# A transformer block with routed experts on one core: token rows stored per expert batch by batch, slots loaded linearly

**Trace summary.** The page is one execution under the profiler, slowest core; times in us unless marked ns, Lnnn a source line. Parts: engine busy times, 40 slices in busy tenths (PEclk is TensorE's granted clock), DMA queues, the critical chain, the costliest instruction groups (busy, mean ns, idle before and its releaser), DMA issues.

```text
span 352.0 us, 5994 instructions
## 1 busy us (share of the span) xinstructions
PE 294.3 (84%) x1874; PEld 173.6 (49%) x1890; DVE 223.6 (64%) x668; ACT 192.8 (55%) x287; POOL 163.8 (47%) x200
## 2 busy tenths in 40 slices
PE   3698899979999999999999896679999998999100
PEld 1354443335433454333332342359999987878000
DVE  7889449974898768663633179616777755566064
ACT  1264669956689977889779401024444443443050
POOL 7113225451445314632314024677777777777231
PEclk9999999987999999999999999579999999999655
DMA  4400000110010101010110010011111111121461
GB/s 106 138 1 0 23 22 0 41 43 0 22 50 28 56 20 52 22 41 20 45 48 22 0 32 1 0 45 54 54 52 51 57 47 54 55 49 57 119 203 60
DMA packets 15862, 15.72 MB, mean 45 GB/s; under 512 B 3640, under 2 KB 13176, under 8 KB 15832
## 3 DMA queue, kind: packets, MB, share of 16 engines
q1 hardware_dynamic: 11624, 9.15, 8.6%
q0 software_dynamic: 2816, 6.17, 6.0%
q10 hardware_dynamic: 1392, 0.02, 0.2%
HBM read 10.67 MB, written 4.65 MB: 44 GB/s over the span
## 4 chain that ended last, share of the span: by engine, by line
PE 53%; DVE 16%; POOL 11%; issue 8%; ACT 6%; DMA 4%; SPq 0%; DVEq 0%; ACTq 0%; POOLq 0%
PE AV L1288 14%; PE S L1275 9%; POOL yrows L591 4%; POOL xg L579 4%; ACT tanh L678 4%; PE R L1223 3%; POOL gvz L571 3%; PE R L1237 2%; PE R L1258 2%; PE S L1405 2%; PE R L1438 2%; PE AV L1422 2%; DMA xg<-h2rows,gidx 2%; DVE room L1189 2%; PE R L1422 2%
## 5 line engine op out<-in xcount | busy, mean ns | idle before, releaser
L678 ACT ACTIVATE tanh<-S 128x1024 f32<-128x1024 f32 x128 | 123.9, 1024 | 26.8 <-PE S L1275 26.0
L1288 PE MATMUL AV<-tanh,gvz 128*32 128x512 f32 x512 | 69.8, 614 | 0.0
L1275 PE MATMUL S<-QA,KA 32*128 32x512 f32 x256 | 49.3, 495 | 5.6 <-ACT tanh L678 2.5
L579 POOL DMA_INDIRECT xg<-h2rows,gidx x39 | 37.5, 961 | 15.1 <-issue 10.7
L591 POOL DMA_INDIRECT yrows<-yv,sidx x39 | 38.6, 990 | 12.5 <-issue 10.1
L707 ACT ACTIVATE tanh<-S 128x344 f32<-128x344 f32 x39 | 17.8, 457 | 48.1 <-PE S L1410 48.1
L456 POOL TENSOR_TENSOR rstd<-ve,mhalf 128x4 f32<-128x4 f32 x12 | 12.6, 1051 | 48.4 <-DVE ve L781 48.3
L1275 PEld LDWEIGHTS S<-QA,KA 32*128 32x128 f32 x256 | 20.7, 183 | 23.6 <-issue 10.7
L1172 DVE TENSOR_TENSOR tanh<-tanh,S 128x344 f32<-128x344 f32 x39 | 19.9, 510 | 16.5 <-ACT tanh L707 16.5
L1181 DVE TENSOR_REDUCE yv<-R 128x128 f32<-128x256 f32 x39 | 16.3, 418 | 15.6 <-DMA yrows<-yv,sidx 14.7
L1312 PE MATMUL AV<-warm 128*128 128x512 bf16 x102 | 25.2, 395 | 0.4 <-issue 0.2
(11 more groups left out here) (200 smaller groups left out, 639.7 us busy)
## 6 DMA issues: line engine op xcount, KB each, us to landing
wraw<-in_L_ffn_Wg SPq DMA_DIRECT2D x8, 172.0 KB
wraw<-in_L_ffn_Wu SPq DMA_DIRECT2D x8, 172.0 KB
xin<-in_L_attn_x SPq DMA_DIRECT2D x4, 256.0 KB, 3.4
h2rows<-h POOLq DMA_DIRECT2D x4, 256.0 KB, 2.8
wraw<-in_L_ffn_Wd SPq DMA_DIRECT2D x8, 128.0 KB
room<-yrows SPq DMA_DIRECT2D x4, 256.0 KB, 4.5
gvz<-yrows SPq DMA_DIRECT2D x4, 256.0 KB, 5.5
out_x<-xin SPq DMA_DIRECT2D x4, 256.0 KB, 2.1
```

The source lines that it names most:

```text
L579: pool.indirect_dma_start(xg[:, j % XRING], None, h2rows, bass.IndirectOffsetOnAxis(ap=gidx[:, j:j + 1], axis=0)).then_inc(gathered[j % XR ...
L678: a.activation(tanh[:, n % 4], S[:, pr], ACT.Tanh, bias=-THRESHOLD * SHARPNESS, scale=SHARPNESS).then_inc(tanh_ready, 1)
L1275: last = mm(S[:, pr, u], KA[r0:r0 + 32, i, kt * P:(kt + 1) * P], QA[r0:r0 + 32, i, :], start=True, stop=True)
L1288: last = mm(AV[32 * lane:32 * lane + 32, :], gvz[:, kt, i, lane], tanh[:, n % 4, lane % 2], start=s == 0, stop=s == STEPS - 1)
```

**Old kernel.**

| what | value |
|---|---|
| time, median of 3 | 355.71 us |
| profiled execution, its own time | 353.73 us |
| its span | 352.0 us |
| mean granted TensorE clock | 0.938 of full |
| PE busy | 294.3 us (84%) |
| VectorE busy | 223.6 us (64%) |
| ScalarE busy | 192.8 us (55%) |
| GpSimd busy | 163.8 us (47%) |
| DMA | 15.72 MB, 45 GB/s on average |

**Reference program.**

```python
x = x + ga * attention(layernorm(x) * (1 + ca) + sa)      # 16 heads of 8; tanh scores, gates, no softmax
h = layernorm(x) * (1 + cb) + sb
logits = h @ Ws + bs                                      # 2048 tokens x 8 experts
topk_w, topk_idx = top_k(logits, 2); topk_w = softmax(topk_w)
y_e = (silu(h @ Wg[e]) * (h @ Wu[e])) @ Wd[e]             # Wg, Wu 128x344, Wd 344x128
x = x + gb * sum over the two chosen e of topk_w * y_e
```

**Change tried.** Each token row is stored twice, once for each of its two experts, into a DRAM region of that expert; the row carries the number of the row of the result and its weight in two columns behind the 128 values. The place in the region is the rank of the row in its expert, which is known batch by batch, so each batch's rows are stored when its choice is made: by 8 indirect DMAs of 128 rows. A slot is then a run of 128 rows of a region, and SyncE loads it with a plain DMA from an address in a table. The table is made in two parts: 17 slots that hold only full tiles of the first three batches run first, and in their midst, after given slots, stand the residual, layernorm, logits and choice of the last batch; the other 22 slots follow from a second table. Rows at the end of a region are filled with pad rows, whose results go to unused places. The weight is applied in the slot's multiplication on VectorE and no longer in the final sum. The results are laid out so that four tokens of one partition stand together. The rings grow from 10 to 15 (loaded rows) and from 4 to 13 (results). While the first 17 slots run, the down product has one PSUM bank instead of two. The dummy matmuls between attention and slots are gone. In the diff the order is constants, SyncE, GpSimd, VectorE, TensorE.

```diff
+    EARLY = -(-(TOP * (NT - TT) * P - E * (P - 1)) // P)
+    LATE = SLOTS - EARLY
+    CAP = NT * P + P
+    ROW = D + 4
+    UNUSED = E - 1
+    XRING = 15
+    YRING = 13
     STEPS = QUADS * TT
...
+    RANK_STEPS = (13, 13, 13, 11)
+    TURN_W_STEPS = (14, 14, 14, 12)
+    LAST_X1, LAST_CENTER, LAST_NORM, LAST_TURN, LAST_LOGIT, LAST_RANK = 1, 2, 3, 5, 7, 9
...
+        h2x = sb("h2x", [P, TOP, TT, ROW])
+        h2 = h2x[:, 0, :, 0:D]
...
-        xg = sb("xg", [P, XRING, D])
-        yv = sb("yv", [P, YRING, D])
+        xg = qkT[:].bitcast(F32).rearrange("p h a t -> p (h a t)")[:, 0:XRING * ROW].rearrange(
+            "p (i c) -> p i c", c=ROW)
+        yv = proj[:].rearrange("p t c -> p (t c)")[:, 0:YRING * D].rearrange("p (i d) -> p i d", d=D)
...
+        def y_bank(m):
+            return 1 if m < EARLY else m % 2
...
+            def load(j):
+                if j >= XRING:
+                    sp.wait_ge(turn_done, j - XRING + 1)
+                    sp.wait_ge(hid_ready, j - XRING + 1)
+                    sp.wait_ge(scattered[(j - XRING) % YRING], 16 * ((j - XRING) // YRING + 1))
+                row = nc.sync.value_load(xaddr[0:1, j:j + 1], min_val=0, max_val=(E * CAP + UNUSED * P) - P)
+                sp.dma_start(xg[:, j % XRING], xrows[bass.ds(row, P)]).then_inc(gathered[j % XRING], 16)
+            sp.wait_ge(table_ready, 1)
+            for b in range(B - 1):
+                sp.wait_ge(x_stored[b], 16 * TOP * TT)
+            for j in range(EARLY):
+                load(j)
+            sp.wait_ge(pads_ready, 2)
+            sp.wait_ge(paddr_ready, 1)
+            for e in range(E):
+                row = nc.sync.value_load(paddr[0:1, e:e + 1], min_val=0, max_val=E * CAP - P)
+                sp.dma_start(xrows[bass.ds(row, P)], pads[:, e]).then_inc(pads_stored, 16)
+            sp.wait_ge(table_ready, 2)
+            sp.wait_ge(x_stored[B - 1], 16 * TOP * TT)
+            sp.wait_ge(unused_stored, 16)
+            sp.wait_ge(pads_stored, 16 * E)
+            for j in range(EARLY, SLOTS):
+                load(j)
+            yr_v = yrows[0:NK * P].rearrange("(k b p t) d -> b k p t d", k=TOP, b=B, t=TT)
             for i in range(YRING):
                 sp.wait_ge(scattered[i], 16 * len(range(i, SLOTS, YRING)))
...
-            def store_h2(b):
+            def second_rows(b):
                 pool.wait_ge(h2_ready, b + 1)
-                pool.dma_start(h2rows[TT * P * b:TT * P * (b + 1)].rearrange("(t p) d -> p t d", p=P),
-                               h2[:]).then_inc(h2_stored, 16)
+                link(g.tensor_copy(h2x[:, 1, :, 0:D], h2))
+                link(g.tensor_copy(h2x[:].bitcast(I32)[:, :, :, D:D + 1], ids[:, :, TT * b:TT * (b + 1)].unsqueeze(3)))
+            def store_rows(b):
+                pool.wait_ge(w_ready, b + 1)
+                pool.wait_ge(addr_ready, b + 1)
+                for k in range(TOP):
+                    for tt in range(TT):
+                        n = TT * b + tt
+                        pool.indirect_dma_start(xrows, bass.IndirectOffsetOnAxis(ap=addr[:, k, n:n + 1], axis=0),
...
+                if b >= 2:
+                    store_rows(b - 2)
...
+            store_rows(B - 2)
             residual(B - 1)
+            pad_ids(NK * P, 2)
             norm2(B - 1)
-            store_h2(B - 1)
-            pool.wait_ge(slot_ready, 1)
-            for n in range(ROWS_POOL):
-                g.tensor_scalar(lo1h[:, n], iotap[:], slot_row[:, n:n + 1], None,
-                                ALU.is_equal).then_inc(onehot_pool_ready, 1)
-            pool.wait_ge(h2_stored, 16 * B)
-            pool.wait_ge(idx_ready, 2)
-            def gather(j):
-                if j >= XRING:
-                    pool.wait_ge(turn_done, j - XRING + 1)
-                pool.indirect_dma_start(xg[:, j % XRING], None, h2rows,
-                                        bass.IndirectOffsetOnAxis(ap=gidx[:, j:j + 1], axis=0)
-                                        ).then_inc(gathered[j % XRING], 16)
-            for j in range(AHEAD):
-                gather(j)
+            second_rows(B - 1)
+            def scatter(j):
+                pool.wait_ge(y_ready, j + 1)
+                pool.indirect_dma_start(yrows, bass.IndirectOffsetOnAxis(
+                    ap=xg.bitcast(I32)[:, j % XRING, D:D + 1], axis=0),
+                    yv[:, j % YRING], None).then_inc(scattered[j % YRING], 16)
             for j in range(SLOTS):
-                if j + AHEAD < SLOTS:
-                    gather(j + AHEAD)
-                if j == 0:
-                    pool.wait_ge(idx_ready, 3)
-                pool.wait_ge(y_ready, j + 1)
-                pool.indirect_dma_start(yrows, bass.IndirectOffsetOnAxis(ap=sidx[:, j:j + 1], axis=0),
-                                        yv[:, j % YRING], None).then_inc(scattered[j % YRING], 16)
+                if j == LAST_RANK - 2:
+                    store_rows(B - 1)
+                scatter(j)
...
-                    dve.wait_ge(h2_stored, 16 * b)
+                    dve.wait_ge(x_stored[b - 1], 16 * TOP * TT)
...
+            def ranks(b):
+                r = full("rank", b)
+                evict = v.tensor_tensor(slot3[:], r[:, 0:TT * E].rearrange("p (n e) -> p n e", e=E),
+                                        ebase[:].unsqueeze(1).to_broadcast([P, TT, E]), ALU.add)
+                if b >= B - 2:
+                    evict = v.tensor_copy(count[:], r[:, TT * E:TT * E + E])
+                evict.then_inc(ring_free, 1)
+                dve.wait_ge(*freed("rank", b))
+            def addresses(b):
+                n0, n1 = TT * b, TT * (b + 1)
+                for k in range(TOP):
+                    last = v.tensor_tensor(slotm[:, k], oh[:, k, n0:n1], slot3[:], ALU.mult)
+                link(last)
+                link(v.tensor_reduce(slot[:], slotm[:], AX_X, ALU.add))
+                v.tensor_copy(addr[:, :, n0:n1], slot[:]).then_inc(addr_ready, 1)
...
+            def find_tiles(j0, n):
+                at = iotas[:, 0:n]
+                link(v.tensor_tensor(beyond[:, 0, 0:n], at.unsqueeze(2).to_broadcast([P, n, E]),
+                                     cum[:, 3].unsqueeze(1).to_broadcast([P, n, E]), ALU.is_ge))
+                link(v.tensor_tensor(beyond[:, 1, 0:n], beyond[:, 0, 0:n],
+                                     step8[:].unsqueeze(1).to_broadcast([P, n, E]), ALU.mult))
+                link(v.tensor_reduce(found[:, :, 0:n], beyond[:, :, 0:n], AX_X, ALU.add))
+                v.tensor_scalar(eot[:, j0:j0 + n], found[:, 0, 0:n], float(E - 1), None, ALU.min)
+                link(v.scalar_tensor_tensor(found[:, 1, 0:n], at, float(P), found[:, 1, 0:n], ALU.mult, ALU.add))
+            def early_table():
+                link(v.tensor_copy(fulli[:], count[:]))
+                link(v.tensor_scalar(fulli[:], fulli[:], 7, None, ALU.arith_shift_right))
+                link(v.tensor_copy(cum[:, 0], fulli[:]))
+                running_sum()
+                v.tensor_scalar(step8[:], cum[:, 0], -float(P), float(CAP), ALU.mult, ALU.add)
+                link(v.tensor_tensor(early[:, 0:E], cum[:, 3], cum[:, 0], ALU.subtract))
+                link(v.tensor_scalar(early[:, 0:E], early[:, 0:E], -1.0, float(EARLY), ALU.mult, ALU.add))
+                link(v.scalar_tensor_tensor(early[:, 0:E], early[:, 0:E], 0.0, cum[:, 0], ALU.max, ALU.min))
+                find_tiles(0, EARLY)
+                v.tensor_copy(xaddr[:, 0:EARLY], found[:, 1, 0:EARLY]).then_inc(table_ready, 1)
...
+            def late_table():
...
+                find_tiles(EARLY, LATE)
+                link(v.tensor_scalar(first[:], early[:, 0:1], float(P), None, ALU.mult))
+                v.tensor_scalar(xaddr[:, EARLY:SLOTS], found[:, 1, 0:LATE], first[:, 0:1], None, ALU.add
+                                ).then_inc(table_ready, 1)
...
+                if b >= 1 and not more:
+                    ranks(b - 1)
+                    addresses(b - 1)
+                    row_weights(b - 1)
+                    early_table()
...
+            def last_post(j):
+                if j == LAST_X1:
+                    post_x1(B - 1)
+                if j == LAST_CENTER:
+                    post_center(B - 1)
+                if j == LAST_NORM:
+                    post_norm(B - 1)
+                if j == LAST_TURN:
+                    post_h2(B - 1)
+                if j == LAST_LOGIT:
+                    post_logit(B - 1)
+                    choose(B - 1)
+                if j == LAST_RANK:
+                    ranks(B - 1)
+                    row_weights(B - 1)
+                    addresses(B - 1)
+                    late_table()
...
-                    v.tensor_tensor(hid[:, j % 2, 0:F], sg[:, j % 2], S[:, j % 2, 1, 0:F],
-                                    ALU.mult).then_inc(hid_ready, 1)
+                    v.scalar_tensor_tensor(hid[:, j % 2, 0:F], sg[:, j % 2], xg[:, j % XRING, D + 1:D + 2],
```

(209 more changed lines are left out.)

95 lines of the change are left out of this document (19 added, 76 removed).

**Effect.** Slower: a run takes 2.1% more time than it did.

The changed kernel takes 361.68 us (median of 4 runs, 361.42 to 362.25) where the kernel before takes 354.99 us in the same runs; the ratio is 1.0206, with a 95% interval of 1.0136 to 1.0277. It is slower, by about 7 us; whether by more than 2%, the interval leaves open. Further down, the time of a changed kernel is the median of its fast runs: three of ten runs with two row buffers, one of ten with the third batch's stores first and one of four with all three edits fell into a slower state, and with them the medians are 353.34, 356.69 and 344.86 us.

The account below looks back on a forecast made before the run. It took the slots as bound by TensorE, 2.13 us each (83 us in all), later by GpSimd's 2.56 us gather-scatter pairs. Sum: 353.7 - 26 + 1 (slots) - 5 (tail) + 3 (attention) = 327 us, range 315 to 340.

Parts of the forecast that it names:

- Attention, with ranking, copies and stores in it, pays 3 us back: In attention: the added ranking, copies and row stores lengthen it by 3 us.
- The way to the other side: Slower case, 0.04: eight stores delay two batches' residual and squares (20 us), slots stall at 17 (15 us); about 362 us.
- I expect slots from about 206 us, a gain of 26: Between attention and slots: first slot starts about 206 us, after the third batch's late stores and first load; gain 26 us.
- The stretch of slots stays as long as it was: Over all 39 slots, 93.4 us before: the moved-in last batch offsets the moved-out gathers, length unchanged.
- Its gain of 7 us from the gathers leaving GpSimd: In the slots: the gathers go to SyncE, worth about 7 us.
- Its cost of 8 us: In the slots: last batch's VectorE and TensorE work, perhaps a wait before slot 17 for late stores; costs 8 us.
- 14 us of VectorE's work against its idle share: In the slots: last batch brings about 14 us of small linked VectorE steps; VectorE has 5.7 us idle in 20.
- The final sum: Tail from the last result on: loses ScalarE's weighting (1.3 us), four-part sums and part of the reload; gain 5 us.

Follow-up runs that it names:

- all three edits: Changed kernel with two row buffers and stores spread, third batch's stores ahead of the last two weight splits, unused rows stored behind the weight loads: 343.53 us, ratio 0.9689.

**Why the prediction was wrong.**

It forecast 327 us, the kernel took 361.7. The main cause of the measured outcome is GpSimd's order of work: each batch's eight row stores stand in one block of 10 us, ahead of what VectorE and TensorE wait for. With a second row buffer and the same stores spread over the next batch, the last such block ahead of two weight splits, and one needless wait on SyncE moved, the kernel took 343.5 us in place of 361.7, 3% less than the kernel before; the work was the same. The second cause is the last batch's work, put between the slots as chains of small steps on VectorE: it cost 11.6 us there, and that stays in the faster kernel.

- **"Attention, with ranking, copies and stores in it, pays 3 us back": the step that failed first, and by most.** It was 16.7 us (last score at 213.3 us, 196.6 before). The forecast gave no working for its 3 us, and no term of its sum holds a wait. What counts is who stands behind the stores in GpSimd's order. VectorE waited 19.2 us in two batches for the residual behind the block, TensorE stood still for 6.1 us of that, and its granted clock, 1.00 over the third and fourth batch in the kernel before, was 0.90 and 0.95. With the stores spread, 9.1 us of attention came back. With the stores of two batches doubled the last score moved by another 20.8 us. 3 us more was a store of pad rows on SyncE ahead of the expert weights, for which the forecast has no term. The remaining 4.8 us of attention were still there with all three edits, 3.0 of them in the third batch, and were not traced to a cause.
- **The way to the other side named the right block, and met the time by luck.** It said that the stores hold up two batches by 20 us and that the slots stall at the 17th for another 15, about 362 us. VectorE did wait 19.2 us, but 9.1 us of that reached the time. There was no stall at the 17th slot; the next slots followed in 2.2 to 2.6 us. Other losses filled the sum, the late start of the slots above all. The block's price and its place ahead of the residual could both be read from the profile and the diff, which speaks for more than the chance of 0.04.
- **"I expect slots from about 206 us, a gain of 26": failed.** The first slot's transpose came at 229.8 us (232.2 before) and its first expert matmul at 234. The distance from the last score to the first expert matmul fell from 36.6 to 20.7 us, a gain of 15.9. The forecast knew that the third batch's stores stand late, but from the first store to that transpose it took 14.2 us, so a start at 206 would have needed them to begin at about 192, under attention. Behind a late attention and two weight splits the stores began at 215.6 us, 2.3 us behind the last score. With the stores ahead of the splits the first slot began 5.8 us earlier and the kernel took 356.6 us.
- **"The stretch of slots stays as long as it was": mis-sized by 10 us.** From the first matmul to the last result 94.0 us became 104.3. (The forecast's 93.4 runs from the first transpose to the last result but one.) Its gain of 7 us from the gathers leaving GpSimd was right: the last 14 slots gained 6.3. Its cost of 8 us was 16.4, all in the first 24 slots. With the last batch finished ahead of them these lost 4.9 us, so 11.6 are the last batch's work. The forecast set 14 us of VectorE's work against its idle share, an average; but the work comes as chains of dependent steps, the longest 5.5 us at a stretch, the next slot stands behind each, and TensorE's clock falls in the gaps (0.83 on average from 260 to 280 us). The other 4.9 fit the single result bank of the first 17 slots, for which the forecast has no term; this is argued from the place where the pace changes and was not tried. As a whole, finishing the last batch ahead of the slots shortened these to 92.6 us and the kernel took 365.4 us, since 14.2 us were lost ahead of them.
- **The final sum: right in kind.** It took 21.4 us in place of 24.8, a gain of 3.4 where 5 was forecast. ScalarE's weighting (1.3 us) is gone, and the reload took 4.0 us in place of 5.3.

**What to carry to other kernels.**

A block of work on an engine that is half idle costs its full length if a busier engine waits for what stands behind it; before adding such a block, list who waits for each item behind it, and cut the block or put it last. Overlapping a chain of small dependent steps with a pipelined loop gains little when both use the same in-order engine: here 14 us were saved ahead of the loop and 12 came back inside it. A wait set early in a queue delays everything later in that queue, even a load that nothing seems to connect with it: here the first load of expert weights left at 39.7 us in place of 10.4.

**What the runs showed of the hardware.**

An indirect DMA of 128 rows costs GpSimd 0.96 to 0.99 us and 0.30 us of issue behind it in all three uses here: gathering rows of 512 bytes, scattering results, and storing rows of 528 bytes. Eight of them are 10 us in which GpSimd does nothing else, and the last has landed 2.3 us after it was begun. The plain loads on SyncE of 128 rows of 528 bytes landed in 1.8 us and took none of GpSimd's time. The Trainium skill, "DMA: Bandwidth & Descriptors", section "SWDGE vs HWDGE vs iDMA", says that descriptors of DMAs issued from GpSimd are computed in software there, those from SyncE by hardware; the traces agree in so far as GpSimd was busy 0.96 us for each DMA of its own and not at all for SyncE's. After TensorE had stood idle for 15 us, eight matmuls took 1.91 us that took 1.00 at the full clock, and after stops of 2.8 and 3.3 us the granted clock fell to 0.50 and 0.66 over 4 us.
